# A two-layer graph network kernel: where the batch norm scale and the second bias are applied, and when the scatter of records may start

### What does this kernel compute?

```python
h = relu(layernorm(x))
# layer 0: attention over the incoming edges of each node (4 heads), then batch norm
xl, xr, e = h @ W_l + b_l, h @ W_r + b_r, edge_attr @ W_e
logits = einsum(leaky_relu(xl[src] + xr[dst] + e, 0.2), att)     # softmax over the edges of one dst
out = segment_sum(xl[src] * alpha, dst) + bias
out = (out - mean) * rsqrt(var + 1e-5) * gamma + beta             # mean, var over the nodes
x = x + gelu(out + h)
# layer 1: graph convolution with self loops
h = relu(layernorm(x))
hW = h @ W
msgs = hW[row] * (dis[row] * dis[col])                            # dis = 1 / sqrt(degree)
x = x + segment_sum(msgs, col) + b                                # "second bias"
```

### Which lines change?

Records are scattered unscaled, so a block may go as soon as it is made; each chunk's sums are multiplied by the batch norm scale after they are loaded (`add_sums`). The first two chunks' x and normalized rows come before the batch norm statistics. The second bias is no longer added in `make_x1` but in the last stage, after the bank's sum. ScalarE normalizes 15 of 16 rows instead of 12. The turned rows `rT` have two buffers; the small batch norm rows move into tiles that are free by then.

```diff
+EARLY = 2
-DVE_ROWS = 4
+DVE_ROWS = 1
...
-        dense = pieces([ROWS * D] * X_RING + [ROWS * ROW] * 2 + [ROWS * D] * (H_RING + 4) + [10 * D])
+        dense = pieces([ROWS * D] * X_RING + [ROWS * ROW] * 2 + [ROWS * D] * (H_RING + 5))
...
-        sq_d, rT = dense[X_RING + 2 + H_RING:X_RING + 4 + H_RING]
+        sq_d, *rT = dense[X_RING + 2 + H_RING:X_RING + 5 + H_RING]
...
# SyncE
+                sp.wait_ge(o_ready, BLOCKS)
+                for m in range(EARLY):
+                    load_x(m)
                 sp.wait_ge(edges_done, 1)
...
-                load_x(0)
                 load_agg(0)
                 for j in range(CHUNKS + 7):
                     if j + 1 < CHUNKS:
-                        load_x(j + 1)
+                        if j + 1 >= EARLY:
+                            load_x(j + 1)
                         load_agg(j + 1)
...
# GpSimd
-                scatter_blocks(pool, o_stored, o_blocks, o_scaled)
+                scatter_blocks(pool, o_stored, o_blocks, o_blocks_made)
...
# ScalarE (rows unchanged but for its place)
-                act.wait_ge(bn_var, 1)
+                act.wait_ge(o_blocks_made, BLOCKS)
                 act.activation(norm_x[:, 0, :], norm_x[:, 0, :], ACT.Sqrt, bias=eps[:, :], scale=1.0 / D).then_inc(root_x, 1)
+                for m in range(EARLY):
+                    rows(m)
+                act.wait_ge(bn_var, 1)
                 act.activation(bn[:, 4, :], bn[:, 1, :], ACT.Sqrt, bias=eps[0:1, :], scale=1.0).then_inc(bn_std, 1)
...
                 def relu_turned(m):
                     act.wait_ge(turned, m + 1)
-                    if m:
-                        act.wait_ge(v_psum, m)
-                    act.activation(rT, ps_turn, ACT.Relu).then_inc(rT_made, 1)
+                    if m >= 2:
+                        act.wait_ge(v_psum, m - 1)
+                    act.activation(rT[m % 2], ps_turn, ACT.Relu).then_inc(rT_made, 1)
...
# VectorE (scale_shift unchanged but for its place)
+                dve.wait_ge(root_x, 1)
+                for m in range(EARLY):
+                    scale_shift(m)
                 add_stats(BLOCKS)
                 dve.drain().then_inc(edges_done, 1)
...
-                for k in range(BLOCKS):
-                    rows = rec[:, k * TILES:(k + 1) * TILES, 0:D]
-                    dve.tensor_tensor(rows, rows, over_r(bn_b[:, :], TILES), ALU.mult).then_inc(o_scaled, 1)
...
                 def add_sums(m):
...
                     dve.tensor_scalar(nw_of(NW_DIS, m), t3(ad[m % 2], ROW)[:, :, CNT], 1.0, None, ALU.add)
+                    dve.tensor_tensor(rows_of(ad[m % 2]), rows_of(ad[m % 2]), over_r(bn_b[:, :], ROWS), ALU.mult)
+                    dve.drain()
...
                 def make_x1(m):
                     dve.wait_ge(gelu_made, m + 1)
                     dve.tensor_tensor(xd_of(m), xd_of(m), hd_of(m), ALU.add)
-                    dve.drain()
+                    dve.drain().then_inc(x1_made, 1)
...
-                    dve.tensor_tensor(t3(xd_of(m), D), t3(xd_of(m), D), over_r(b2_b[:, :], ROWS), ALU.add).then_inc(x1_made, 1)
...
# last stage, VectorE: b2_ps is a copy of the second bias in PSUM
+                dve.tensor_copy(b2_ps, b2_b[:, :])
...
-                        dve.tensor_tensor(row, ps[:, bass.ds(at_bank, 512)], row, ALU.add).then_inc(added, 1)
+                        dve.tensor_tensor(row, ps[:, bass.ds(at_bank, 512)], row, ALU.add)
+                        dve.drain()
+                        dve.tensor_tensor(t3(row, D), t3(row, D), over_r(b2_ps, TILES_BANK), ALU.add).then_inc(added, 1)
```

More of the change, by code:

```diff
@@ L180, in pieces @@
             return views
-        dense = pieces([ROWS * D] * X_RING + [ROWS * ROW] * 2 + [ROWS * D] * (H_RING + 4) + [10 * D])
+        dense = pieces([ROWS * D] * X_RING + [ROWS * ROW] * 2 + [ROWS * D] * (H_RING + 5))
         xd, ad, hd = dense[0:X_RING], dense[X_RING:X_RING + 2], dense[X_RING + 2:X_RING + 2 + H_RING]
-        sq_d, rT = dense[X_RING + 2 + H_RING:X_RING + 4 + H_RING]
-        vd = dense[X_RING + 4 + H_RING:X_RING + 6 + H_RING]
-        bn_rows = dense[X_RING + 6 + H_RING]
-        bn, bn_ab = (bn_rows[0:1, a * D:b * D].rearrange("p (j c) -> p j c", c=D) for a, b in ((0, 8), (8, 10)))
+        sq_d, *rT = dense[X_RING + 2 + H_RING:X_RING + 5 + H_RING]
+        vd = dense[X_RING + 5 + H_RING:X_RING + 7 + H_RING]
+        bn = is_end[0:1, 0:6 * D].rearrange("p (j c) -> p j c", c=D)
+        bn_ab = w_ea[0:1, 512:512 + 2 * D].rearrange("p (j c) -> p j c", c=D)
         edge_sizes = [2 * GROUP * D] * (GROUPS + 2) + [GROUP * P, GROUP * D, TILES * D] + [TILES * H] * 3 + \
@@ L439, in build @@
         vecs_copied = sem("vecs_copied")
-        o_scaled = sem("o_scaled")
         tile_rows = sem("tile_rows")
@@ L512, in _, with load_x @@
                 loads(BLOCKS - 1, True)
+                def load_x(m):
+                    if m >= X_RING:
+                        sp.wait_ge(x1_stored[m % X_RING], 16 * (m // X_RING))
+                    sp.dma_start(xd_of(m), chunk_at(x, D, m)).then_inc(xd_in[m % X_RING], 16)
                 for j, v in enumerate((bias, gamma, beta)):
                     sp.dma_start(vecs[:, j, :], v.unsqueeze(0)).then_inc(vecs_in, 16)
+                sp.wait_ge(o_ready, BLOCKS)
+                for m in range(EARLY):
+                    load_x(m)
                 sp.wait_ge(edges_done, 1)
@@ L523, in _ @@
                 sp.wait_ge(pads_stored, 48)
[L525 to L528, removed]
                 def load_agg(m):
@@ L661, in _, with rows @@
                 over_groups(act, group, finish_block, lambda k, last: take_z(k, GROUPS - 1))
+                act.wait_ge(o_blocks_made, BLOCKS)
+                act.activation(norm_x[:, 0, :], norm_x[:, 0, :], ACT.Sqrt, bias=eps[:, :], scale=1.0 / D).then_inc(root_x, 1)
+                def rows(m):
+                    act.wait_ge(x_scaled, m + 1)
+                    act.wait_ge(xd_in[m % X_RING], 16 * (m // X_RING + 1))
+                    if m >= H_RING:
+                        act.wait_ge(turned, m - H_RING + 1)
+                    for r in range(DVE_ROWS, ROWS):
+                        at = slice(r * D, (r + 1) * D)
+                        last = act.activation(hd_of(m)[:, at], xd_of(m)[:, at], ACT.Relu,
+                                              bias=nw_of(NW_SHIFT, m)[:, r:r + 1], scale=nw_of(NW_SCALE, m)[:, r:r + 1])
+                    last.then_inc(h_made, 1)
+                for m in range(EARLY):
+                    rows(m)
                 act.wait_ge(bn_var, 1)
-                act.activation(norm_x[:, 0, :], norm_x[:, 0, :], ACT.Sqrt, bias=eps[:, :], scale=1.0 / D).then_inc(root_x, 1)
                 act.activation(bn[:, 4, :], bn[:, 1, :], ACT.Sqrt, bias=eps[0:1, :], scale=1.0).then_inc(bn_std, 1)
@@ L705, in _ @@
                         square(j - 3)
-                    if j < CHUNKS:
+                    if EARLY <= j < CHUNKS:
                         rows(j)
@@ L806, in weigh @@
                     for j in range(ROWS // 2):
-                        last = pe.matmul(ps_v[:, j * P:(j + 1) * P], rT[:, j * P:(j + 1) * P], w_2[:, :],
+                        last = pe.matmul(ps_v[:, j * P:(j + 1) * P], rT[m % 2][:, j * P:(j + 1) * P], w_2[:, :],
                                          start=True, stop=True)
@@ L1036, in finish_block, with scale_shift @@
                     dve.drain().then_inc(o_blocks_made, 1)
+                def scale_shift(m):
+                    scale, at = nw_of(NW_SCALE, m), slice(m * ROWS, (m + 1) * ROWS)
+                    if m >= S_RING:
+                        dve.wait_ge(h_made, m - S_RING + 1)
+                    dve.reciprocal(scale, norm_x[:, 0, at])
+                    dve.drain()
+                    dve.scalar_tensor_tensor(out=nw_of(NW_SHIFT, m), in0=norm_x[:, 1, at], scalar=-0.5,
+                                             in1=scale, op0=ALU.mult, op1=ALU.mult)
+                    dve.drain().then_inc(x_scaled, 1)
+                    dve.wait_ge(xd_in[m % X_RING], 16 * (m // X_RING + 1))
+                    if m >= H_RING:
+                        dve.wait_ge(turned, m - H_RING + 1)
+                    for r in range(DVE_ROWS):
+                        at = slice(r * D, (r + 1) * D)
+                        dve.tensor_scalar(hd_of(m)[:, at], xd_of(m)[:, at], nw_of(NW_SCALE, m)[:, r:r + 1],
+                                          nw_of(NW_SHIFT, m)[:, r:r + 1], ALU.mult, ALU.add)
                 for j in range(2):
@@ L1064, in _ @@
                 dve.drain()
-                dve.tensor_tensor(bn[:, 6, :], vecs[:, 0, :], bn[:, 5, :], ALU.subtract)
+                dve.tensor_tensor(bn[:, 2, :], vecs[:, 0, :], bn[:, 5, :], ALU.subtract)
                 dve.drain()
-                dve.tensor_tensor(bn[:, 7, :], bn[:, 6, :], bn_ab[:, 0, :], ALU.mult)
+                dve.tensor_tensor(bn[:, 0, :], bn[:, 2, :], bn_ab[:, 0, :], ALU.mult)
                 dve.drain()
```

(4 more changed lines are left out.)

### What did one profiled run look like?

How to read it: one execution, slowest core, us unless ns; L and a number is a source line. 1 busy time by engine, 2 the same in 40 slices (tenths; PEclk the granted TensorE clock), 3 DMA queues, 4 the chain that set the end, 5 groups by cost and what they waited for, 6 DMA issues and landing times. The chain is left out here.

```text
span 2417.9 us, 34395 instructions
## 1 busy us (share of the span) xinstructions
PE 1392.9 (58%) x7038; PEld 1087.9 (45%) x7039; DVE 1535.8 (64%) x4553; ACT 1081.3 (45%) x2805; POOL 1659.1 (69%) x1592
## 2 busy tenths in 40 slices
PE   1341616262433425253047877878744689999998
PEld 0221405141322314142024444444434589999998
DVE  5448575666757585856459999999942345555555
ACT  1433526252534435351047877777610123444444
POOL 6777777777777777740877777777447777777600
PEclk9665858676766767686568888888855555555555
DMA  6422414132323222110046777666552357878875
GB/s 87 103 72 53 118 43 117 34 99 72 98 72 95 74 71 73 44 37 15 17 148 213 210 218 220 210 214 206 173 128 47 82 128 154 177 177 184 188 165 112
DMA packets 445813, 287.07 MB, mean 119 GB/s; under 512 B 363297, under 2 KB 394383, under 8 KB 445681
## 3 DMA queue, kind: packets, MB, share of 16 engines
q1 hardware_dynamic: 388455, 237.18, 35.9%
q0 software_dynamic: 50496, 48.42, 9.9%
q10 hardware_dynamic: 6730, 0.21, 0.7%
HBM read 172.85 MB, written 116.72 MB: 120 GB/s over the span
## 5 line engine op out<-in xcount | busy, mean ns | idle before, releaser
L581 POOL DMA_INDIRECT work<-in_x,idx_stage x784 | 812.2, 1036 | 250.2 <-issue 238.8
L1340 PE MATMUL ps<-rec,work 128*128 x2368 | 522.8, 422 | 104.7 <-POOLq L1263 76.7
L425 POOL DMA_INDIRECT agg<-rec,row_i x392 | 441.6, 1127 | 205.7 <-issue 118.0
L1340 PEld LDWEIGHTS ps<-rec,work 128*128 128x128 f32 x2368 | 510.5, 332 | 117.7 <-issue 117.2
L1267 POOL DMA_INDIRECT rec<-vt,edge_tab x392 | 391.5, 999 | 120.8 <-issue 112.3
L731 PE MATMUL ps<-ident,work 128*128 128x128 f32 x392 | 85.1, 383 | 469.8 <-ACT work L622 469.8
L1370 DVE TENSOR_TENSOR work<-ps,norm_x 128x1024 f32<-128x1024 f32 x152 | 186.1, 1224 | 252.1 <-PE ps L1340 246.6
L622 ACT ACTIVATE work<-work,small 128x64 f32<-128x64 f32 x784 | 265.8, 426 | 125.8 <-DVE small L844 125.8
L1290 ACT ACTIVATE ps<-ps,rec 128x64 f32<-128x64 f32 x784 | 168.9, 303 | 293.5 <-PE ps L1340 292.2
L731 PEld LDWEIGHTS ps<-ident,work 128*128 128x128 f32 x392 | 65.4, 197 | 481.6 <-ACT work L622 481.6
L689 ACT ACTIVATE work<-work,nw 128x64 f32<-128x64 f32 x588 | 199.9, 429 | 89.5 <-DMA work<-in_x 57.5
(11 more groups left out here) (217 smaller groups left out, 2233.6 us busy)
## 6 DMA issues: line engine op xcount, KB each, us to landing
work<-in_x SPq DMA_DIRECT2D x98, 512.0 KB, 4.2
agg<-work SPq DMA_DIRECT2D x49, 520.0 KB
work<-agg SPq DMA_DIRECT2D x49, 520.0 KB, 4.2
x1t<-work SPq DMA_DIRECT2D x49, 512.0 KB, 5.1
vt<-work SPq DMA_DIRECT2D x49, 512.0 KB, 6.7
work<-vt SPq DMA_DIRECT2D x98, 256.0 KB
work<-x1t SPq DMA_DIRECT2D x98, 256.0 KB
out_x<-work SPq DMA_DIRECT2D x97, 256.0 KB, 3.0
```

The lines of the kernel that those rows point to most:

```text
L425: pool.indirect_dma_start(agg, bass.IndirectOffsetOnAxis(ap=row_i[:, a:a + 1].bitcast(U32), axis=0), rec[:, a, 0:ROW], None, bounds_check= ...
L581: pool.indirect_dma_start(xg[s][:, a:a + D], None, x, bass.IndirectOffsetOnAxis(ap=idx_stage[s][:, i:i + 1].bitcast(U32), axis=0), bounds_ ...
L1340: last = pe.matmul(acc[:, bass.ds(to[k], D)], onehot[:, r * OH + k * P:r * OH + (k + 1) * P], msgs[:, bass.ds(of[k], D)], start=False, sto ...
```

### What were the times without the change?

| | us |
|---|---|
| median of three runs | 2421.22 (2420.97 to 2422.96) |
| profiled execution, its own time | 2419.66 |
| span of the profile | 2417.9 |

### What was predicted before the run?

The prediction took the scatter of records to bound the kernel between edge and dense stage. 95 us gained up to the last chunk's sum and 3 us allowed for the last stage gave 2421 - 95 + 3 = 2329 us, range 2312 to 2350.

### Did it help?

Change in run time: -4.1%.

The changed kernel takes 2324.17 us (median of four, 2315.57 to 2326.26) against 2421.09 us for the kernel before on the same chips: ratio 0.9593, 95% interval 0.9567 to 0.9619, 98.5 us by the ratio. The prediction was 2329 us.

The account below looks back on a forecast made before the run.

Parts of the forecast that it names:

- The start of the dense stage: Between edge and dense stage: scatter starts near 1065, block 0 lands near 1145, first record sum moves 1234 to 1152, 82 us.
- The rate: Dense stage: 9.8 us a chunk instead of 10.46, 30 us in all; VectorE 8.9 and ScalarE 9.1 us of work.
- The end by the last scatter: Dense stage's end: scatter needs 563 us, ends near 1635; last chunk summed at 1641 instead of 1736.6, 95 us, not 112.
- The pass that adds the second bias in the last stage: Last stage: bias pass of 0.7 us and a drain per turn fit into VectorE's idle time; 3 us allowed.
- The rival of 115 us more: Last stage: second pass lengthens the TensorE, ScalarE, VectorE loop by 0.76 us in each of 152 turns, 2441 us; slower 0.03.

### Why was the prediction right?

The main cause of the gain: GpSimd may start the scatter of the edge records 86 us earlier (first scatter at 1062.7 us instead of 1148.9), because it no longer waits for the batch norm scale, and the dense stage was made short enough to use that. Neither half does it alone. With the early scatter and nothing of the dense cuts the kernel took 2388 us, which is 32 of the 98 us gained. With the dense cuts and the scatter started only when the batch norm scale was ready it took 2394 us, about 25 of the 98.

- **The start of the dense stage, forecast 82 us earlier, came 86.4 us earlier.** The forecast took the scatter's start from the end of GpSimd's last gather (1065) and 80 us for the first block's 49 scatters, so that block 0 landed near 1145 and released the first chunk. The block was quicker: at 1.36 us a scatter, the second block began at 1129.4. What came last was the end of the statistics, behind which SyncE loads an edge table and zeroes the tables' padding; only then, at 1142.7, did the first load of sums go out. The first two chunks' rows on ScalarE fitted in as forecast, but only just: they ended at 1138.9, the variance at 1139.0.
- **The rate, forecast 9.8 us a chunk, was 9.91** (10.46 before). VectorE and ScalarE each have 9.1 us of work in it (426 us in 47 chunks), against 8.9 and 9.1 forecast. The second buffer of turned rows is what lets both run at 91.5%: with one buffer a chunk took 11.12 us, and the kernel 2359 us. In VectorE's own time the scale pass that came and the bias pass that left cost the same (1.22 us each).
- **The end by the last scatter held in its mechanism, and its number came out right by luck.** The forecast let the last chunk wait for the last of the eight blocks and so took 95 us from the two stages instead of 112. The last chunk's sum came at 1638.9, forecast 1641, and leaving the last block's 49 scatters out took 15 to 18 us off. But two terms were off and cancelled. The last scatter started at 1622.5, not 1635: the forecast's own figures, 1065 and 563 us, give 1628, and it gives no reason for the 7 us above that; the scatter then started at 1062.7 and took 560 us. And from there to the last sum it took 16.4 us, not 6. The forecast saw only the load. It did not see that the load waits in SyncE's in-order queue ahead of the stores that VectorE needs, so VectorE stops with the passes of earlier chunks still to do.
- **The pass that adds the second bias in the last stage, forecast 3 us, costs about 1 at most.** The stage took 644.6 us before and 644.2 after, and 643.1 with the pass left out. Its first part goes at the pace of GpSimd's gathers (busy 214 of 280 us, TensorE 189), its second at that of TensorE's matmuls (343 of 363 us), at a granted clock of 0.50, the lower level (1.2 GHz), in both kernels (0.51 in the first part before). VectorE's wait for TensorE took up the pass. The rival of 115 us more, that every batch would pay for the pass, failed there: by the program the one-hot matrices are made up to three batches ahead, and TensorE waited only 5.4 us for VectorE.
- **Not forecast:** the tail from the last sum to the first gather is 6 us shorter. It was 28 to 31 us in every trace with two buffers of turned rows and 33 to 37 in every one with one; why was not looked into.

The Trainium skill, page "Perfetto Trace Analysis", section "Optimization Strategy", says that a gap that repeats on the engine that should be saturated can mean too few buffers. The trace agrees: ScalarE's gap of up to 6.1 us before it copies the turned rows, 97 us in 25 waits between 1236 and 1730 us before the change, went with the second buffer, and 91.7 us in 21 waits came back with one.

### What carries over to other kernels?

When a producer that runs at a nearly fixed pace (here 392 scatters, 553 to 566 us in every trace that made all of them) feeds a consumer stage, compute both the consumer's rate and the producer's end, and take the later: a change that helps one is worth only what the other allows. Move a scale behind such a producer if it commutes with it, and pay for it with a pass taken from the same engine and given to a stage where the trace shows that engine waiting for another. Then look at whether the moved pass slows the producer itself: here it does, as the next section shows.

Where the producer ends last, look at what stands behind its wait in an in-order DMA queue. Here stores needed by VectorE stood there; issuing them ahead of the load should return part of the 16.5 us, but that wasn't tried.

### What did the runs show of the hardware?

A VectorE pass with both inputs in SBUF holds up a scatter, and one with an input in PSUM doesn't. In the kernel after, GpSimd scatters while VectorE runs three passes of 3.42 us over the same records. Timeline, the scatters from 1112 to 1122 us:

```profile
1112.74 0.98 POOL L426 DMA_INDIRECT agg<-rec,row_i  x1 [0.30 <-issue]
...
1116.60 3.46 POOL L426 DMA_INDIRECT agg<-rec,row_i  x1 [0.30 <-issue]
1120.37 0.98 POOL L426 DMA_INDIRECT agg<-rec,row_i  x1 [0.31 <-issue]
1121.66 0.98 POOL L426 DMA_INDIRECT agg<-rec,row_i  x1 [0.30 <-issue]
```

and VectorE's passes there:

```profile
1111.62 3.42 DVE L1023 TENSOR_TENSOR work<-ps,carry 128x3136 f32<-128x3136 f32 x1
...
1115.79 3.42 DVE L1030 TENSOR_TENSOR rec<-rec,work 128x3136 f32<-128x3136 f32 x1
...
1121.03 3.42 DVE L1036 TENSOR_TENSOR rec<-rec,ps 128x3136 f32<-128x3136 f32 x1
```

The scatter issued within the pass with both inputs in SBUF took 3.46 us, until that pass ended plus 0.9 us; beside the two passes with one input in PSUM scatters kept their 0.98 us. The Trainium skill, page "SBUF — State Buffer", section "SBUF: two separate sides", says that VectorE and GpSimd take a shared port pair as an exclusive lock, also for a VectorE operation with two SBUF inputs when the GpSimd operation reads SBUF. The trace agrees, and the scatters before the change, 3.0 us each beside the scaling of the records (L1076, both inputs in SBUF), fit the same rule.

The dense stage shows it once a chunk, at the scale pass that the change brought in, which reads the sums and the scale (`bn_b`) from SBUF:

```profile
1307.94 1.22 DVE L1105 TENSOR_TENSOR work<-work,bn_b 128x1024 f32<-128x1024 f32 x1
```

```profile
1308.18 1.83 POOL L426 DMA_INDIRECT agg<-rec,row_i  x1 [0.30 <-issue]
1310.32 0.99 POOL L426 DMA_INDIRECT agg<-rec,row_i  x1 [0.30 <-issue]
```

In the whole trace after, 47 scatters start within the 49 scale passes and take 83.0 us, 37 us more than 0.98 each. Another 26 start within the pass that adds the residual (L1133, both inputs in SBUF) and take 14 us more. Each that starts well within one of these passes ends 0.84 to 0.87 us after it. Of the 560 us of the scatter 57 are such excess over 0.98 us a scatter. The total hardly changed (562 us before, with the same 57), because the bias pass and the scaling of the records slowed the scatter before. But the scatter's end sets the end of the dense stage, so this is a cost of where the scale pass stands, which the forecast didn't look at. The last stage has the second bias in PSUM (`b2_ps`); with the scale there too the scatter might end up to 37 us earlier, an estimate from these counts. Of that at most the 15 to 18 us could be had that the kernel gained without the last block, since the rate of 9.91 us a chunk comes next. It wasn't tried.
